# Stage prologues of a nine-stage hybrid kernel: where the stages wait for constants and weights, when weights are sent, and where composed products and routing stand

## What was changed

The wait for the constants moves out of the common start of a stage to the first instruction that reads them (`constants_in`). Where the stage before is neither rotary nor latent and not absent, the first four pieces of weights (`ahead`) are sent before the stage starts; for latent they are sent inside pattern, ahead of its last store. The attention stages wait for their pieces in front of the first product that uses them, and their clearing of head buffers stands behind the first mean and the first xn (rotary, pattern, grouped alike). Latent loads its inputs to the composed products in two halves, its composed products become events behind the first mid products, and its normalisation buffers lie elsewhere in memory. In both feed-forward stages the gate and up products of tiles 0 and 1 stand ahead of `shares`, and the matmul of the expert's weights becomes an event of its own.

```diff
-            if params:
-                eng.wait_ge(c_in, 16 * (s + 1))
+        def stage_start(eng, s):
+
             if s:
                 for other in (PE, V, A, G):
                     eng.wait_ge(other.sem, other.at(("end", s - 1)))
 
+        def constants_in(eng, s):
+
+            eng.wait_ge(c_in, 16 * (s + 1))
+
         def round_start(eng, loop, b):
 
...
-        def send_pieces(sp, pieces, first):
-
-            for i, (src, n) in enumerate(pieces):
+        def ahead(s):
+
+            return NRAW if s and plan[s - 1] not in ("rotary", "latent") else 0
+
+        def send_pieces(sp, pieces, first, begin=0, end=None):
+
...
+                send_pieces(sp, pieces, first[s], 0, ahead(s))
+                stage_start(sp, s)
                 sp.dma_start(c[:, :], io[f"c_{name}"]).then_inc(c_in, 16)
-                send_pieces(sp, pieces, first[s])
+                send_pieces(sp, pieces, first[s], ahead(s))
 
...
-            begin += [("mean", 1), ("squared", 1), ("shares", 0), ("chosen", 0), ("combine", 0), ("turned", 0)]
+            begin += [("mean", 1), ("squared", 1), ("up", 0), ("silu", 0), ("up", 1), ("silu", 1), ("shares", 0), ("chosen", 0), ("combine", 0), ("turned", 0)]
             for b in range(1, NB):
                 for step, kinds in enumerate(chain):
...
-                if i < N:
+                if 1 < i < N:
                     events += [("up", i), ("silu", i)]
                 if 0 < i <= N:
                     events += [("hi", i - 1), ("lo", i - 1)]
                 if i < N:
-                    events.append(("h", i))
+                    events += [("weights", i), ("h", i)]
                 events += before[i]
                 if i >= 2:
                     events.append(("down", i - 2))
...
             def sync(sp, s):
-                stage_start(sp, s, params=False)
+                pieces = [(io[f"w_ffn{j}"][t], TW + P) for t in range(nt)]
+                send_pieces(sp, pieces, first[s], 0, ahead(s))
+                stage_start(sp, s)
                 sp.dma_start(c[:, :], io[f"c_ffn{j}"]).then_inc(c_in, 16)
-                send_pieces(sp, [(io[f"w_ffn{j}"][t], TW + P) for t in range(nt)], first[s])
+                send_pieces(sp, pieces, first[s], ahead(s))
 
             def pool(pool, s):
...
                                            XL[:, k, ch * L:(ch + 1) * L], k == 0, k == KD - 1)
                             last.then_inc(PE.sem, PE.step((s, part, i)))
+                    elif kind == "weights":
+                        i = b
+                        g, ch, t = seq[i]
                         if routed(i):
...
+                    if ev == ("logits", 0):
+                        constants_in(dve, s)
+                        nc.vector.memset(cw, 0.0).then_inc(V.sem, V.step())
...
-            def vec_begin(self, dve, s):
+            def vec_clear(self, dve, s):
                 nc.vector.memset(self.MB[:, :, :, :].bitcast(F32), 0.0).then_inc(V.sem, V.step())
                 nc.vector.memset(self.VA[:, :, :, :, :], 0.0).then_inc(V.sem, V.step())
+
+            def vec_begin(self, dve, s):
                 if self.k_tiles:
                     nc.vector.memset(self.KZ[:, :, :, :].bitcast(F32), 0.0).then_inc(V.sem, V.step((s, "alone")))
                 dve.wait_ge(V.sem, V.last())
...
+                    if kind not in ("mean", "var") and not ready:
+                        constants_in(pe, s)
+                        pe.wait_ge(G.sem, G.at(("cut", first[s] + len(p1) - 1)))
+                        ready = True
...
+                    if b == NB - 1:
+                        stages[s + 1]["ahead"](sp, s + 1)
                     sp.wait_ge(V.sem, V.at((s, ("out", b, KD - 1))))
                     sp.dma_start(gated_pattern[:, :, b * L:(b + 1) * L], gated[:, :, :]).then_inc(kept, 16)
...
+                        if ev == ("mean", 0):
+                            heads.vec_clear(dve, s)
+                        elif ev == ("xn", 0):
+                            begin()
...
             events = [("mean", 0), ("squared", 0), ("var", 0), ("dev", 0), ("xn", 0), ("xn cut", 0)]
-            events += [("mid", 0, m) for m in range(3)] + [("kp", 0), ("mid squared", 0), ("power", 0, 0), ("power", 0, 1),
-                                                           ("mid dev", 0), ("scale", 0), ("mid cut", 0), ("tokens", 0)]
+            events += [("mid", 0, m) for m in range(3)] + [("mid squared", 0), ("kp", 0), ("composed", 0), ("composed", 1),
+                                                           ("power", 0, 0), ("power", 0, 1), ("mid dev", 0), ("scale", 0), ("mid cut", 0)]
+            events += [("composed", n) for n in range(2, 4 + HP)] + [("tokens", 0)]
...
+            def composed_bank(n):
+                return bank[(0, 1, 2, 3, 6, 7)[n % 6]]
+
+            def send_ahead(sp, s):
+                send_pieces(sp, p1, first[s], 0, ahead(s))
+
             def sync(sp, s):
-                stage_start(sp, s, params=False)
+                stage_start(sp, s)
+                half = M_LAT.at["wvn"][0]
                 sp.dma_start(c[:, :], io["c_latent"]).then_inc(c_in, 16)
-                sp.dma_start(comp[:, :], io["m_latent"]).then_inc(comp_in, 16)
-                send_pieces(sp, p1, first[s])
+                sp.dma_start(comp[:, 0:half], io["m_latent"][:, 0:half]).then_inc(comp_in, 16)
+                send_pieces(sp, p1, first[s], ahead(s))
+                sp.dma_start(comp[:, half:], io["m_latent"][:, half:]).then_inc(comp_out_in, 16)
                 sp.wait_ge(G.sem, G.at(("cut", first[s] + npieces - 1)))
...
-                cut_pieces(pool, d1, first[s])
+                constants_in(pool, s)
+                cut_pieces(pool, d1[:ahead(s)], first[s])
...
+                        if ev == ("xn cut", 0):
+                            cut_pieces(pool, d1[ahead(s):], first[s] + ahead(s))
...
-                pe.wait_ge(G.sem, G.at(("cut", first[s] + npieces - 1)))
-
-                pe.wait_ge(comp_in, 16)
...
-                pe.wait_ge(V.sem, V.at((s, "composed cut", n - 1)))
...
+                    elif kind == "composed":
+                        n = ev[1]
+                        if n == 0:
+                            pe.wait_ge(comp_in, 16)
+                        elif n == 4:
+                            pe.wait_ge(comp_out_in, 16)
+                        if n >= 6:
+                            by_vec.append((s, ("composed", n - 6)))
                     elif kind == "mid":
+                        if ev[1:] == (0, 0):
+                            pe.wait_ge(G.sem, G.at(("cut", first[s])))
                         pe.wait_ge(G.sem, G.at((s, ("xn cut", ev[1]))))
+                    elif ev == ("kp", 0):
+                        pe.wait_ge(G.sem, G.at(("cut", first[s] + npieces - 1)))
                     elif kind == "power":
...
                     elif kind == "mx":
                         by_vec += [(s, (what, ev[1])) for what in ("kc", "qc", "qn")]
```

More of the change, by code:

```diff
@@ L198, in later @@
             return max(whats, key=lambda what: table.get((count.name, what), (0, None))[0])
-        def send_pieces(sp, pieces, first):
-            for i, (src, n) in enumerate(pieces):
+        def ahead(s):
+            return NRAW if s and plan[s - 1] not in ("rotary", "latent") else 0
+        def send_pieces(sp, pieces, first, begin=0, end=None):
+            for i, (src, n) in list(enumerate(pieces))[begin:end]:
                 p = first + i
@@ L1045, in pe @@
                 if kind in ("ek", "eq"):
+                    if ev[1] == 0:
+                        pe.wait_ge(G.sem, G.at(("cut", self.last_piece)))
                     for other, what in stacked(ev):
@@ L1254, in pe @@
             def pe(pe, s):
-                heads.s = s
-                pe.wait_ge(G.sem, G.at(("cut", first[s] + npieces - 1)))
+                heads.s, heads.last_piece, ready = s, first[s] + npieces - 1, False
                 for ev in events:
@@ L1374, in after_last, with begin @@
                     dve.wait_ge(V.sem, V.last())
[L1376 to L1386, removed]
+                def begin():
+                    heads.vec_begin(dve, s)
+                    nc.vector.memset(two_rows[:, :].bitcast(F32), 0.0).then_inc(V.sem, V.step())
+                    nc.vector.memset(BVR[:, :].bitcast(F32), 0.0).then_inc(V.sem, V.step())
+                    after_last()
+                    for r in (0, 32):
+                        nc.vector.tensor_copy(two_rows[r:r + 1, :], ones[r:r + 1, :]).then_inc(V.sem, V.step())
+                        nc.vector.tensor_copy(BVR[r:r + 1, :], c[r:r + 1, C.whole("bv")]).then_inc(V.sem, V.step())
+                    after_last()
+                    nc.vector.tensor_tensor(BVR[32:33, :], c[32:33, C.whole("bv")], BVR[32:33, :].bitcast(F32),
+                                            ALU.subtract).then_inc(V.sem, V.step((s, "bias rows")))
                 for ev in events:
@@ L1401, in vec @@
                     elif kind == "xn":
```

(95 more changed lines are left out.)

75 lines of the change are left out of this document (30 added, 45 removed).

## What the kernel has to compute

```python
# x: (4, 512, 256), float32; top_k: 2 (layer 0), 4 (layer 1)
x = x + L0_attn_a(layernorm(x))        # stage 0, mamba
x = x + L0_ffn(layernorm(x))           # stage 1, ffn0: 8 experts of 128 columns, 256 shared
x = x + L0_attn_b(layernorm(x))        # stage 2, rotary
x = x + L0_ffn(layernorm(x))           # stage 3, ffn0
x = x + L1_attn_a(layernorm(x))        # stages 4 and 5, pattern and latent
x = x + L1_ffn(layernorm(x))           # stage 6, ffn1: 16 experts of 176 columns, 704 shared
x = x + L1_attn_b(layernorm(x))        # stage 7, grouped
x = x + L1_ffn(layernorm(x))           # stage 8, ffn1
# a feed-forward stage
probs = softmax(x @ gate_w.T); w, i = top_k(probs)
combine = one_hot(i) * (w / w.sum())   # (tokens, experts)
out = sum_e (silu(x @ Wg_e) * (x @ Wu_e)) @ Wd_e * combine[:, e] + shared(x)
# latent attention: query and key weights of a head meet only in their product,
# as do value and output weights, so the kernel composes q_b_w with kv_b_w and
# kv_b_w with o_w once and uses the products for all tokens
```

## Where the time went without the edit

| | before |
|---|---|
| median of 3 runs | 4559.63 us |
| profiled execution, its own time | 4549.46 us |
| its span | 4547.7 us |
| mean granted TensorE clock | 0.915 |
| PE busy | 3830.8 us (84%) |
| DVE busy | 2576.8 us (57%) |
| ACT busy | 1675.3 us (37%) |
| POOL busy | 1356.0 us (30%) |
| chain that ended last: PE, DVE, ACT, POOL, DMA | 53%, 23%, 5%, 3%, 1% |

### Profiler output for the unedited kernel

How to read it: one execution, slowest core, us unless ns; L and a number is a source line. 1 busy time by engine, 2 the same in 40 slices (tenths; PEclk the granted TensorE clock), 3 DMA queues, 4 the chain that set the end, 5 groups by cost and what they waited for, 6 DMA issues and landing times.

```text
span 4547.7 us, 45570 instructions
## 1 busy us (share of the span) xinstructions
PE 3830.8 (84%) x16352; PEld 2483.2 (55%) x16352; DVE 2576.8 (57%) x4355; ACT 1675.3 (37%) x2871; POOL 1356.0 (30%) x1074
## 2 busy tenths in 40 slices
PE   6869778887978874898999887999878888879999
PEld 4647534435844432555555546788644444457887
DVE  5645356664456652768677755433356666654333
ACT  2433246653235540232323233222245555532222
POOL 3234312214320102333323314444221211143442
PEclk8979889998989996999999998999989999989999
DMA  1010000001000002100010111000000000010000
GB/s 56 1 38 5 29 1 1 1 1 42 1 22 5 5 10 78 26 19 25 18 26 17 26 31 41 21 29 5 16 1 1 1 1 1 1 58 21 26 12 19
DMA packets 32765, 83.35 MB, mean 18 GB/s; under 512 B 6304, under 2 KB 7456, under 8 KB 32288
## 3 DMA queue, kind: packets, MB, share of 16 engines
q1 hardware_dynamic: 32544, 80.44, 5.7%
HBM read 59.44 MB, written 4.19 MB: 14 GB/s over the span
## 4 chain that ended last, share of the span: by engine, by line
PE 53%; DVE 23%; ACT 5%; POOL 3%; issue 2%; DMA 1%; SPq 0%; DVEq 0%; POOLq 0%; ACTq 0%
PE ps L226 11%; PE ps L228 10%; PE ps L227 10%; DVE max_cols L1149 7%; PE ps L1096 4%; DVE max_cols L2142 3%; PE ps L1090 2%; PE ps L296 2%; PE ps L1081 2%; DVE q_lo L2126 2%; ACT probs L1126 1%; PE ps L1086 1%; PE ps L800 1%; PE ps L1940 1%; PE ps L1077 1%
## 5 line engine op out<-in xcount | busy, mean ns | idle before, releaser
L1149 DVE TENSOR_REDUCE max_cols<-ps 128x1 fp32r<-128x512 f32 x1024 | 635.9, 680 | 285.6 <-PE ps L1081 284.9
L1126 ACT ACTIVATE probs<-ps 128x512 f32<-128x512 f32 x1024 | 546.4, 603 | 247.0 <-PE ps L1090 157.0
L754 POOL TENSOR_TENSOR h_lo<-h,h_hi 128x512 fp32r<-128x512 f32 x304 | 392.5, 1291 | 815.3 <-ACT h_hi L834 815.3
L911 DVE TENSOR_TENSOR gated<-silu,ps 128x512 f32<-128x512 f32 x288 | 198.0, 688 | 687.2 <-PE ps L228 657.4
L828 ACT ACTIVATE silu<-ps 128x512 f32<-128x512 f32 x304 | 181.9, 598 | 926.8 <-PE ps L228 926.7
L226 PE MATMUL ps<-xn_hi,w_hi 128*128 128x512 f32 x1216 | 479.4, 394 | 0.0
L227 PE MATMUL ps<-xn_lo,w_hi 128*128 128x512 f32 x1216 | 476.0, 391 | 0.0
L228 PE MATMUL ps<-xn_hi,w_lo 128*128 128x512 f32 x1216 | 475.6, 391 | 0.0
L330 POOL CAST o_hi<-o_scaled 128x512 fp32r<-128x512 f32 x64 | 39.1, 612 | 897.2 <-DVE o_scaled L1171 897.2
L1096 PE MATMUL ps<-probs,v_aug 128*32 128x512 f32 x2048 | 302.1, 665 | 0.0
L226 PEld LDWEIGHTS ps<-xn_hi,w_hi 128*128 128x128 f32 x1216 | 230.7, 190 | 49.4 <-issue 1.0
(11 more groups left out here) (463 smaller groups left out, 7899.0 us busy)
## 6 DMA issues: line engine op xcount, KB each, us to landing
raw<-in_w_ffn SPq DMA_DIRECT2D x76, 448.0 KB, 3.3
raw<-raw SPq DMA_DIRECT2D x256, 64.0 KB, 2.0
composed_inputs<-in_m_latent SPq DMA_DIRECT2D x1, 5120.0 KB, 15.6
raw<-in_w_mamba SPq DMA_DIRECT2D x8, 448.0 KB, 6.0
raw<-in_w_latent SPq DMA_DIRECT2D x5, 448.0 KB, 16.9
x<-in_x SPq DMA_DIRECT2D x4, 512.0 KB, 6.5
gated_pattern<-gated SPq DMA_DIRECT2D x4, 512.0 KB, 3.1
raw<-gated_pattern SPq DMA_DIRECT2D x4, 512.0 KB, 4.2
```

The costliest lines, as they stand in the source:

```text
L754: nc.gpsimd.tensor_tensor(HL[:, b % 3, :], hb[:, b % 2, :], HH[:, b % 3, :].bitcast(F32), ALU.subtract).then_inc(G.sem, G.step((s, ev)))
L911: nc.vector.tensor_tensor(ga if routed(i) else hb[:, i % 2, :], sg[:, i % 2, :], bank[2 + i % 2], ALU.mult).then_inc(V.sem, V.step((s, "ga ...
L1126: nc.scalar.activation(self.PB[:, n % 8, :], self.scores(n), ACT.Exp, scale=self.scale).then_inc(A.sem, A.step((s, ("exp", n))))
L1149: nc.vector.tensor_reduce(self.MB[:, self.tile_of(g, h) % 2, q, col:col + 1], self.psum(ev), op=ALU.max, axis=AX.X, negate=True).then_inc( ...
```

## Timing with the edit

New time over old: 0.9747, so faster.

| | before | after |
|---|---|---|
| median | 4561.52 us (4 runs, 4549.64 to 4569.51) | 4443.99 us (4 runs, 4432.82 to 4454.3) |
| profiled execution, its own time | 4549.46 us | 4442.63 us |
| its span | 4547.7 us | 4440.8 us |
| mean granted TensorE clock | 0.915 | 0.924 |
| PE busy | 3830.8 us (84%) | 3833.4 us (86%) |

After to before is 0.9747, with a 95% interval of 0.973 to 0.9765: 117.5 us between the medians, 106.9 us between the two profiled spans. The engines do the same work; the kernel waits less.

The account below looks back on a forecast made before the run. Gaps at each stage's start were taken to lie on the chain that sets the end; 42 + 15 + 13 + 9 + 13 + 6 = 98 us, from 4559.6 to 4462, likeliest 4465, 8 in 10 between 4430 and 4500.

Parts of the forecast that it names:

- Latent's front: Start of latent: mean starts at once, GpSimd's four weight cuts then bind, first mid product comes 52 us earlier.
- Latent's composed products: Latent, behind the first mid products: partly in idle TensorE time, partly in the way, taking 10 us back; 42 us net.
- Pattern: Start of pattern: its 16.0 us wait before the first mean shrinks, layer norm running beside the cuts; 15 us gained.
- The forecast's way to slower: Composed products and clearings land in VectorE-set chains, TensorE's clock drops in long loops; ends at 4585 us; slower, 0.02.
- Rotary and grouped: Starts of both stages: rotary gains 13 us with its wait for all pieces; grouped 9 us, clearing moved behind xn.
- the two tiles: ffn1, idle 14.3 us before turned: room for two tiles of about 3 us each; with constants and bubble, 6.5 a stage.
- ffn0: Both ffn0 stages: routing of round 1 already hid the two tiles, so 3 us a stage, 6 in two.
- Mamba: Mamba's start: still waits for its constants, so 0 us gained.

## Looking back

### Why the prediction was right in its direction and total, and short in latent

The change made the kernel 117.5 us faster, 4561.5 to 4444.0 us; 98 us were forecast (4465 us, with 4430 to 4500 as the range). The main cause is the start of the latent stage: with that stage alone put back as it was, it took 54.7 us more (1011.0 for 956.3) and the kernel's median rose from 4444.0 to 4506.1 us. The total came near partly because misses went opposite ways: between the two profiled executions latent gave 15.3 us more than forecast, and the other stages together 6.4 less (49.6 for 56).

**Latent's front, right in mechanism and nearly in size.** The forecast was that the layer norm would start at once, that GpSimd's four weight cuts would set the first mid product (latent's first matmul on the normalised x), and that this would come 52 us earlier. It came 50.1 us earlier (24.8 us into the stage for 74.9). With the weights not sent ahead it came 6.2 us later, behind cuts that began 7.3 us later. With the composed products alone back at the head of the stage it came at 48.1 us: 23.3 of the 50.1 us are their place, and the other 26.8 are what the change did besides: the waits, the early weights, the inputs loaded in halves and VectorE's set-up moved back. Over the whole stage these two undoings cost 19.7 and 6.0 us. That the rest is the layer norm running beside the cuts and no longer behind them fits the traces, but no run undid the waits alone.

**Latent's composed products, mis-sized.** The forecast let them take back 10 us at their new place, behind the first mid products. They cost 4.2 us between the first mid product and the mean of round 1, read from a run with them back at the head (148.3 us for 152.5), and 2.6 to 4.7, read from a run in which only the order of squares and kp (the rotation of the first keys) was put back (161.5 us, for 158.9 and 156.8 in two executions without composed products there). Two reasons are in the rows. They fill time in which TensorE waited: for the 4.2 us that stretch holds 11.3 us more of TensorE's busy time (130.7 for 119.4). And they ran at 2.4 GHz: 32 of them took 3.68 us behind the mid products, at a granted clock of 1.00, where 64 took 13.9 us at 0.50 at the head of the stage.

**Latent's order of squares and kp, missed.** The diff swapped two entries of one list, so that GpSimd squares the mid products before it takes up the rotation of the first keys and not after. Put back alone, that order cost 9.0 us in latent. It is what turned the stretch behind the first mid product from a loss into a gain of 6.4 us against the kernel before: 9.0 for the order, less 2.6 for the products. The sum for latent is then 50.1 + 6.4, and 0.8 behind the mean of round 1: 57.3 for a forecast of 42.

**Pattern, right in mechanism and spoiled by the clock.** 15 us were forecast and 8.0 came; up to the first row maximum 15.3 were gained, and late in the stage the lead was 17.8. Then this execution lost 9.8 us in the last round. Of the changed kernel, and then of the kernel before, the same 94 matmuls of that round, by stretch:

```profile
1623.40:1652.00 28.60, 24.87 (x94) 0.59 0.00 1
```

```profile
1664.80:1686.10 21.30, 16.02 (x94) 1.00 0.00 1
```

They took 28.6 us at a granted clock of 0.59 in one and 21.3 us at 1.00 in the other, and 22.3 us at 0.92 in three further executions with the changed pattern code. Six executions with this code gave 418.6 to 428.4 us for the stage, so 8.0 to 17.8 us less than the one execution of the kernel before. Those with weights sent inside it (428.4, 420.7, 419.4, 419.4) and those without (428.2, 418.6) spread alike, so the early DMA is not the reason; what is, no run shows. The forecast's way to slower, a lower clock that gives all back and ends at 4585 us, thus appeared in this one round; over the whole span the mean granted clock rose from 0.915 to 0.924.

**Rotary and grouped, right in the order of size.** 13 and 9 us were forecast, 14.1 and 10.9 measured, as their waits for all pieces went and the clearings ran beside the layer norm. Rotary varied from 493.8 to 503.4 us in six executions of the changed code and the profiled one was the shortest, so its gain is 4.5 to 14.1 us and the near hit owes something to luck. Grouped took 693.2 to 697.6 us, 10.2 to 14.6 less.

**ffn1, the two tiles over-sized.** 6.5 us a stage were forecast: 2 for the constants and 4.5 for two tiles moved into the idle time ahead of turned (6 us of products, less 1.5 for a bubble behind turned). 2.8 and 4.2 came; in five executions of this code it was 2.8 to 6.2 and 4.2 to 7.3. With the tiles put back behind the routing, the remainder of tile 3 came only 2.4 and 0.9 us later in the two stages (0.9 to 2.5 in the second, against all five). So the tiles were the term that was too large. In the timeline of the changed kernel:

```profile
2664.18 0.80 PE L819 MATMUL ps<-combine,w_hi 128*128 128x512 f32 x1 [0.78 <-DVE combine L924]
...
2665.82 0.80 PE L819 MATMUL ps<-combine,w_hi 128*128 128x512 f32 x1 [0.85 <-DVE h L937]
2666.42 3.43 PE L304 MATMUL ps<-sq,c 128*128 128x512 f32 x4
2669.04 1.03 PE L233 MATMUL ps<-xn_hi,w_hi 128*128 128x512 f32 x1
```

The expert's weights wait for combine, and those of tile 1 for h of tile 0. From turned at 2662.31 to round 1's var, the third line, lie 4.1 us; in the kernel before it was 7.8 us (2752.16 to 2759.93), with the two tiles, about 6.6 us of products, in between. So 3.7 us came out of that place, and part of it was lost again by tile 3. The late wait for the constants brought the mean 2.0 us earlier in both stages. In stage 6 turned came only 0.8 us earlier (36.5 us into the stage for 37.3), in stage 8 3.8 (33.7 for 37.5). Only stage 8 has its first four pieces sent ahead, as stage 6 stands behind latent; GpSimd's cuts of the first pieces ended 3.8 us earlier in stage 8 and 1.3 in stage 6. That fits, but no run undid it.

**ffn0, right in the order of size.** 3 us a stage were forecast, 4.6 and 6.2 measured. In five executions of this code the two stages took 227.6 to 228.9 and 226.4 to 231.7 us, so 3.4 to 4.7 and 0.9 to 6.2 less; the 6.2 is the best of them. The forecast that the two tiles are worth little here held: they add nothing that can be shown, since with them put back the stages took 227.5 and 228.6 us. The gain is in the start: the mean came 1.8 to 1.9 us earlier, and turned at 28.5 and 27.2 us for 31.3 in the kernel before.

**Mamba, right.** Nothing was forecast, and it took 1.2 us more (292.0 to 293.2).

The profiled spans differ by 106.9 us and the medians by 117.5; the profiled execution of the kernel before was 12 us below its median, so the table by stage understates the whole somewhat.

### What to carry to other kernels

A wait at the top of a stage costs all that could have run beside what it waits for: put each wait at the first instruction that reads the data, then look for the engine that now sets the start (here GpSimd's cuts). Set-up products that only later work needs were cheap behind the first real products, where TensorE was clocked up and had gaps (4.2 us), and dear at the head of the stage, where all waited for them (23.3 us). When a diff reorders events, read every pair that changed places on every engine: here the order of two GpSimd tasks was worth more (9.0 us) than latent's early weights (6.0), and more than the two tiles in a stage (2.4). And before a stage's gain in one pair of profiles is believed, look at how that stage varies: pattern moved by 9.8 us and rotary by 9.6 with their code unchanged.

### What the runs showed of the hardware

TensorE stayed at its low clock, 0.50 of full speed, through 13.8 us of unbroken work. At the head of latent, by stretch, of the kernel before, then of the run with the composed products at the head again:

```profile
1739.50:1753.30 13.80, 13.80 (x64) 0.50 0.00 0
```

```profile
1683.00:1696.80 13.80, 13.80 (x65) 0.50 0.56 216
```

and behind the mid products in the changed kernel:

```profile
1702.60:1706.10 3.50, 3.50 (x33) 1.00 0.16 40
```

At the head of the stage, where TensorE had stood idle before them (38.9 us in the kernel before), these matmuls ran at 1.2 GHz in all three executions that have them there (the third, with latent as before in the changed kernel, also 0.50 over 13.8 us). Behind the mid products, when the clock had already risen, the same matmuls ran at 2.4 GHz. The Trainium skill, in "TensorE: Matmul & The Clock Gate", section "What's actually happening", has the throttle released by how busy TensorE has lately been; here 13.80 us of busy time in 13.80 left it in place, in each of the three. No run tried why. A busy share in a profile does not tell the clock; the granted clock has to be read beside it.

VectorE's small routing operations stretched while GpSimd cut weights. In ffn1's start in the changed kernel:

```profile
2657.71 1.80 POOL L226 TENSOR_TENSOR w_lo<-raw,w_hi 128x768 fp32r<-128x768 f32 x1
2657.74 1.85 DVE L898 TENSOR_TENSOR eq<-c,idf 128x64 f32<-128x64 f32 x1
...
2659.89 0.23 DVE L898 TENSOR_TENSOR eq<-c,idf 128x64 f32<-128x64 f32 x1
```

The same operation took 1.85 us beside a cut of GpSimd that ran from 2657.71 to 2659.51, and 0.23 us once the cuts were over. The Trainium skill, in "SBUF — State Buffer", section "SBUF: two separate sides", has VectorE operations with two operands in on-chip memory and GpSimd share a pair of ports that one of them holds for a whole instruction; the trace agrees, as the operation began 0.03 us behind the cut's start and ended 0.08 us behind its end. This is no cost of the change: in the kernel before the same operation took 1.85 us beside the cuts as well.
